# A convolution layer's preparation, merged and spread over other engines

**Profiler page.** One profiled execution on the slowest core, in us unless ns is written; L12 is line 12 of the kernel. 1 busy time (PEld: TensorE's weight loads), 2 busy tenths in 40 slices (PEclk: granted clock), 3 DMA queues, 4 the chain that ended last, 5 costly groups with the idle time before them and its releaser, 6 DMA issues. The chain is left out here.

```text
span 4133.8 us, 110095 instructions
## 1 busy us (share of the span) xinstructions
PE 3305.9 (80%) x44204; PEld 2598.6 (63%) x44204; DVE 2532.7 (61%) x4215; ACT 1739.2 (42%) x2820; POOL 1845.0 (45%) x810
## 2 busy tenths in 40 slices
PE   3669999994749999998388787888888556788887
PEld 1259999993329999997144444444444446677776
DVE  4257667675247676675178767777778464454554
ACT  0456666662256666664233333233332112233332
POOL 1047667673017676764133333333333057733333
PEclk9779999997859999999588888888988559999999
DMA  3134444445214444446920000000000444433333
GB/s 139 55 72 102 104 104 102 95 101 161 101 41 94 101 104 102 101 91 168 211 58 17 17 32 17 32 17 17 32 17 22 173 167 94 93 57 56 58 59 48
DMA packets 136493, 334.30 MB, mean 81 GB/s; under 512 B 26160, under 2 KB 92080, under 8 KB 118320
## 3 DMA queue, kind: packets, MB, share of 16 engines
q1 hardware_dynamic: 86304, 245.52, 23.4%
q0 software_dynamic: 31200, 52.78, 6.2%
q10 hardware_dynamic: 18480, 28.75, 2.9%
HBM read 187.12 MB, written 89.91 MB: 67 GB/s over the span
## 5 line engine op out<-in xcount | busy, mean ns | idle before, releaser
L570 POOL TENSOR_SCALAR sa_hy<-sa_hy 128x2048 f32<-128x2048 f32 x66 | 502.4, 7612 | 385.1 <-ACT sa_hy L670 385.1
L1076 POOL TENSOR_TENSOR at_pair<-at_q,at_v 128x1024 f32<-128x1024 f32 (+15 forms) x256 | 355.6, 1392 | 708.1 <-PE at_paired L1246 708.0
L600 PE MATMUL sa_out<-sa_A,cl_v_table 128*128 128x128 f32 x4224 | 526.8, 281 | 2.7 <-DVE sa_A L774 2.7
L600 PEld LDWEIGHTS sa_out<-sa_A,cl_v_table 128*128 128x128 f32 x4224 | 489.8, 193 | 16.4 <-DVE sa_A L774 3.1
L647 PE MATMUL sa_pairs<-sa_hx_own,sa_ahy 128*64 128x128 f32 x8192 | 497.8, 274 | 0.0
L774 DVE COPY sa_A<-sa_pairs 128x1024 f32<-128x1024 f32 x256 | 313.6, 1225 | 264.0 <-PE sa_pairs L647 264.0
L647 PEld LDWEIGHTS sa_pairs<-sa_hx_own,sa_ahy 128*64 128x64 f32 x8192 | 443.2, 137 | 0.0
L1704 POOL DMA_INDIRECT out<-ffn_res,ffn_xt x142 | 240.9, 1697 | 367.6 <-DMA out<-ffn_res,ffn_xt 296.3
L658 ACT COPY sa_scores<-sa_singles 128x512 f32<-128x512 f32 x528 | 281.3, 586 | 213.8 <-PE sa_singles L594 213.8
L567 POOL TENSOR_TENSOR sa_hx<-sa_ramp,cl_where 128x2048 f32<-128x2048 f32 x66 | 239.0, 3621 | 251.2 <-DMA sa_minus_y<-in_minus_y 187.6
L619 PE MATMUL sa_singles<-sa_scores,sa_hy_t 128*64 128x64 f32 x8192 | 288.2, 228 | 28.6 <-issue 17.6
(11 more groups left out here) (305 smaller groups left out, 5817.5 us busy)
## 6 DMA issues: line engine op xcount, KB each, us to landing
sa_wy<-rows_y SPq DMA_DIRECT2D x136, 512.0 KB, 6.4
sa_hx_own<-sa_hx SPq DMA_DIRECT2D x264, 256.0 KB, 4.5
slots<-in_c_empty ACTq DMA_DIRECT2D x1, 18815.0 KB, 107.8
ffn_xt<-slots SPq DMA_DIRECT2D x142, 132.5 KB, 2.1
ffn_all_w<-in_f_experts ACTq DMA_DIRECT2D x2, 4632.0 KB, 19.1
gn_x<-in_x_in SPq DMA_DIRECT2D x4, 2048.0 KB, 14.9
fe_x<-in_x_in SPq DMA_DIRECT2D x16, 512.0 KB, 3.5
base<-fe_base POOLq DMA_DIRECT2D x16, 512.0 KB, 2.9
```

Source lines behind the costliest of these rows:

```text
L570: return nc.gpsimd.tensor_scalar(buf, buf, 1.0, 1.0, ALU.min, ALU.subtract)
L600: mm = nc.tensor.matmul(out_ps[:, 0:P], v_table[:, x], A[:, x], start=(x == 0), stop=(x == HS - 1), skip_group_check=True)
L1076: nc.gpsimd.tensor_tensor(dst, q_part, v_part, ALU.mult).then_inc(pool_b.done(f"pair{i}"), 1)
```

**Old kernel.**

| | us |
|---|---|
| median of 3 runs | 4141.88 (4135.07 to 4143.65) |
| profiled execution, its own time | 4135.84 |
| its span in the trace | 4133.8 |

**Reference program.**

```python
high_up = resize(high_feature, (B, 256, 64, 64), 'bilinear')        # from 32x32
query_feature = conv1x1(concat([high_up, group_norm(x)]), W1, b1)   # 128 channels
value_feature = conv1x1(high_up, W2, b2)                            # 128 channels
q = conv1x1(query_feature, Wq, bq); k = conv1x1(value_feature, Wk, bk)
v = conv1x1(value_feature, Wv, bv); off = conv1x1(query_feature, Woff, boff)
# each of 4096 places: 32 points at (place + off), k and v sampled bilinearly there
attn = softmax(einsum('bnc,bnpc->bnp', q, k_s) / 4)
out = einsum('bnp,bnpc->bnc', attn, v_s)
x = x + relu(batch_norm(conv1x1(concat([out, high_up]), Wb)))
```

**Modification.** The statistics phase also resizes image one: ScalarE scales, GpSimd adds (and VectorE adds the last half after the statistics). Its loads of x come in eight pieces through four buffers. `features_phase` and `tables_phase` become one `prep_phase`, in which each chunk's q and k are projected and split while the next chunk's features are computed; x, base and the constants of both are loaded through double buffers. In the prep phase of image one GpSimd resizes image two and writes it to device memory, from where the prep phase of image two reads it by chunks; there is no resize phase any more. In the opening of the sampling, ScalarE takes the query and the eight scores first and the rows (`wy`) last, the constants are loaded once in the statistics phase, and VectorE waits for the first `hat_y` only where it is read. `end_split`, `begin_split` and `take_off` hold the same operations as the loops before. The diff, cut:

```diff
-def norm_phase(nc, x_dram, group_mean, gamma, beta, rmean, rvar, gn, bn):
+def norm_phase(nc, x_dram, w, gn, bn, up, small, where, q_parts):
...
-        x_sb = sb("x", [P, BATCH * CHUNKS, HALVES, CHUNK])
+        x_sb = sb("x", [P, 8, HALVES, CHUNK])
...
         def _(sp):
-            for i in range(4):
-                sp.dma_start(x_sb[:, 4 * i:4 * i + 4], x_dram[4 * i:4 * i + 4].rearrange("c p k n -> p c k n")).then_inc(parts[i].sem, 16)
-            sp.dma_start(avg[:], group_mean).then_inc(ready, 16)
-            for i, src in enumerate((gamma, beta, rmean, rvar)):
-                sp.dma_start(par[:, i], src).then_inc(ready, 16)
+            for h in range(HALVES):
+                sp.dma_start(high[h][:], w["high"][0, :, h].rearrange("p (y x) -> p y x", x=S)).then_inc(high_loaded[h], 16)
+            for i in range(8):
+                if i >= 4:
+                    sp.wait_ge(dve_t.sem, dve_t.upto(0, f"stats{4 * (i - 4) + 3}"))
+                two = x_sb[:, 2 * (i % 4):2 * (i % 4) + 2]
+                sp.dma_start(two, x_dram[2 * i:2 * i + 2].rearrange("c p k n -> p c k n")).then_inc(parts[i], 16)
+                if i == 3:
+                    sp.dma_start(avg[:], w["gmean"]).then_inc(ready, 16)
+                    for k, src in enumerate((gamma, beta, rmean, rvar)):
+                        sp.dma_start(par[:, k], src).then_inc(ready, 16)
+                    for dst, src in small:
+                        sp.dma_start(dst[:], src).then_inc(ready, 16)
...
+            nc.gpsimd.memset(where[:, :, ROWPAIRS * CELLS:], 0.0).then_inc(cleared, 1)
+            nc.gpsimd.memset(q_parts[:, TOKENS:], 0.0).then_inc(cleared, 1)
+            for h in range(HALVES):
+                pool.wait_ge(act_t.sem, act_t.upto(0, f"r{h}"))
+                nc.gpsimd.tensor_tensor(wide[h][:, :, :, 0], q[h][:, :, 0:S], r[h][:], ALU.add).then_inc(pool_t.done(f"even{h}"), 1)
+                nc.gpsimd.tensor_tensor(wide[h][:, :, :, 1], q[h][:, :, 2:], r[h][:], ALU.add).then_inc(pool_t.done(f"odd{h}"), 1)
+            pool.wait_ge(act_t.sem, act_t.upto(0, "tr0"))
+            rows = up[:, 0].rearrange("p (y e x) -> p y e x", e=2, x=SIDE)
+            nc.gpsimd.tensor_tensor(rows[:, :, 0], tall_q[0][:, 0:S], tall_r[0][:], ALU.add).then_inc(pool_t.done("rows_even"), 1)
+            nc.gpsimd.tensor_tensor(rows[:, :, 1], tall_q[0][:, 2:], tall_r[0][:], ALU.add).then_inc(pool_t.done("rows_odd"), 1)
+            pool.wait_ge(pool_t.sem, pool_t.upto(0, "rows_odd"))
+            pool.wait_ge(cleared, 2)
...
             act_t.credit(act)
+            def scaled(step, dst, src, factor):
+                nc.scalar.activation(dst, src, ACT.Identity, scale=factor).then_inc(act_t.done(step), 1)
+            for h in range(HALVES):
+                act.wait_ge(high_loaded[h], 16)
+                scaled(f"q{h}", q[h][:, :, 1:S + 1], high[h][:], 0.25)
+                scaled(f"left{h}", q[h][:, :, 0:1], high[h][:, :, 0:1], 0.25)
+                scaled(f"right{h}", q[h][:, :, S + 1:], high[h][:, :, S - 1:], 0.25)
+                scaled(f"r{h}", r[h][:], high[h][:], 0.75)
+            for h in range(HALVES):
+                act.wait_ge(pool_t.sem, pool_t.upto(0, f"odd{h}"))
+                src = wide[h][:].rearrange("p y x e -> p y (x e)")
+                scaled(f"tq{h}", tall_q[h][:, 1:S + 1], src, 0.25)
+                scaled(f"top{h}", tall_q[h][:, 0:1], src[:, 0:1], 0.25)
+                scaled(f"bottom{h}", tall_q[h][:, S + 1:], src[:, S - 1:], 0.25)
+                scaled(f"tr{h}", tall_r[h][:], src, 0.75)
...
+            rows = up[:, 1].rearrange("p (y e x) -> p y e x", e=2, x=SIDE)
+            v.wait_ge(act_t.sem, act_t.upto(0, "tr1"))
+            nc.vector.tensor_tensor(rows[:, :, 0], tall_q[1][:, 0:S], tall_r[1][:], ALU.add).then_inc(dve_t.done("rows_even"), 1)
+            nc.vector.tensor_tensor(rows[:, :, 1], tall_q[1][:, 2:], tall_r[1][:], ALU.add).then_inc(dve_t.done("rows_odd"), 1)
...
+def prep_phase(nc, b, x_dram, base_dram, resized_dram, w, gn, up, qf, vf, q_parts, k_parts, v_table, where, rows_y):
...
+        splits = [f"{n}{c}" for c in range(CHUNKS) for n in "kq"]
...
+            def load(c):
+                sp.dma_start(x_sb[:, c % 2], x_dram[b * CHUNKS + c]).then_inc(x_loads[c % 2], 16)
+            def load_up(c):
+                if not resident:
+                    sp.dma_start(up_ch[:, c % 2], resized_dram[:, :, c * CHUNK:(c + 1) * CHUNK]).then_inc(up_loads[c % 2], 16)
+            load_up(0)
+            for dst, src in consts[:6]:
                 sp.dma_start(dst[:], src).then_inc(ready, 16)
+            load(0)
+            for dst, src in consts[6:]:
+                sp.dma_start(dst[:], src).then_inc(ready, 16)
+            load_up(1)
+            load(1)
+            for dst, src in late:
+                sp.dma_start(dst[:], src).then_inc(ready_late, 16)
+            for c in range(CHUNKS):
+                sp.wait_ge(dve_t.sem, dve_t.upto(0, f"base{c}"))
+                sp.dma_start(base_dram[b * CHUNKS + c], base[:, c % 2]).then_inc(stores[c % 2], 16)
+                if c + 2 < CHUNKS:
+                    sp.wait_ge(act_t.sem, act_t.upto(0, f"gn1_{c}"))
+                    load(c + 2)
+                    sp.wait_ge(pe_t.sem, pe_t.upto(0, f"qf{c}"))
+                    load_up(c + 2)
...
+        if resident:
+            @block.gpsimd
+            def _(pool):
+                pool_t.credit(pool)
...
+                for h in range(HALVES):
+                    own()
+                    pool.dma_start(high[:], w["high"][1, :, h].rearrange("p (y x) -> p y x", x=S)).then_inc(high_loaded, 16)
+                    pool.wait_ge(high_loaded, 16 * (h + 1))
+                    scaled(f"quarter{h}", quarter[:, :, 1:S + 1], high[:], 0.25)
+                    scaled(f"left{h}", quarter[:, :, 0:1], high[:, :, 0:1], 0.25)
+                    scaled(f"right{h}", quarter[:, :, S + 1:], high[:, :, S - 1:], 0.25)
+                    scaled(f"rest{h}", rest[:], high[:], 0.75)
+                    own()
+                    sum_of(f"even{h}", wide[:, :, :, 0], quarter[:, :, 0:S], rest[:])
+                    sum_of(f"odd{h}", wide[:, :, :, 1], quarter[:, :, 2:], rest[:])
+                    own()
+                    src = wide[:].rearrange("p y x e -> p y (x e)")
+                    scaled(f"tq{h}", tall_q[:, 1:S + 1], src, 0.25)
+                    scaled(f"top{h}", tall_q[:, 0:1], src[:, 0:1], 0.25)
+                    scaled(f"bottom{h}", tall_q[:, S + 1:], src[:, S - 1:], 0.25)
+                    scaled(f"tr{h}", tall_r[:], src, 0.75)
+                    own()
+                    if h:
+                        pool.wait_ge(up_stored, 16)
+                    rows = next_up[:].rearrange("p (y e x) -> p y e x", e=2, x=SIDE)
+                    sum_of(f"rows_even{h}", rows[:, :, 0], tall_q[:, 0:S], tall_r[:])
+                    sum_of(f"rows_odd{h}", rows[:, :, 1], tall_q[:, 2:], tall_r[:])
+                    own()
+                    pool.dma_start(resized_dram[:, h], next_up[:]).then_inc(up_stored, 16)
+                pool.wait_ge(up_stored, 32)
...
+            def split(name):
...
-                    last = groups[i - 4]
-                    if last[0] in "qk":
-                        pe.wait_ge(act_t.sem, act_t.upto(0, f"whole_{last}"))
-                    else:
-                        pe.wait_ge(dve_t.sem, dve_t.upto(0, last))
-                if kind in "qk":
-                    src = qf if kind == "q" else vf
-                    mm = nc.tensor.matmul(dst, (wq if kind == "q" else wk)[:], src[:, n * CHUNK:(n + 1) * CHUNK], start=True, stop=True)
-                elif kind == "v":
+                    pe.wait_ge(act_t.sem, act_t.upto(0, f"whole_{splits[i - 4]}"))
+                c = int(name[1:])
+                if name[0] == "k":
+                    pe.wait_ge(dve_t.sem, dve_t.upto(0, f"vf{c}"))
+                else:
+                    pe.wait_ge(act_t.sem, act_t.upto(0, f"qf{c}"))
+                nc.tensor.matmul(ring[:, i % 4], (wk if name[0] == "k" else wq)[:], (vf if name[0] == "k" else qf)[:, c * CHUNK:(c + 1) * CHUNK],
+                                 start=True, stop=True).then_inc(pe_t.done(name), 1)
+            for c in range(CHUNKS):
+                if resident:
+                    u = [up[:, k, c * CHUNK:(c + 1) * CHUNK] for k in range(HALVES)]
+                else:
+                    u = [up_ch[:, c % 2, k] for k in range(HALVES)]
+                    pe.wait_ge(up_loads[c % 2], 16 * (c // 2 + 1))
+                if c:
+                    pe.wait_ge(dve_t.sem, dve_t.upto(0, f"vf{c - 1}"))
+                for k in range(HALVES):
+                    mm = nc.tensor.matmul(ps[:, 1], w2[:, k], u[k], start=(k == 0), stop=(k == 1))
+                mm.then_inc(pe_t.done(f"vf{c}"), 1)
+                if c:
+                    split(f"q{c - 1}")
+                    pe.wait_ge(dve_t.sem, dve_t.upto(0, f"base{c - 1}"))
```

(235 more changed lines are left out.)

143 lines of the change are left out of this document (18 added, 125 removed).

**Forecast.** Features were taken as bound by TensorE, tables by the ScalarE-VectorE split chain, merged chunks by TensorE. Terms -97 -21 -30 -20 = -168, with a few us taken off for stalls, gave 3978 us, 8 in 10 between 3955 and 4015.

**Effect.** Faster: a run takes 3.3% less time than it did.

The kernel takes 3995.43 us (median of 4 runs, 3989.07 to 4003.7) for 4140.05 us before (4 runs): ratio 0.9667, 95% interval 0.965 to 0.9684, some 145 us less. The profiled execution took 3996.56 us, its span is 3994.8 for 4133.8. TensorE's busy time went from 3305.9 to 3280.0 us and the mean granted clock from 0.892 to 0.908.

A forecast was written before the change was run, and what follows sets the result against it.

The forecast's parts named there:

- TensorE bounds a merged chunk, 12 matmuls at 0.88 us.: Merged prep phases: eight chunks take 84 us, bound by TensorE; with constants and tail 117 for 165.6 us, -97 in all.
- The resizes leave the path, -51.: Resize of image one overlaps the statistics loads, -21; that of image two leaves the path with its block, -30.
- GpSimd's resize of image two fits under the first prep phase, with only a few microseconds taken off for stalls.: First prep phase: GpSimd alone needs an estimated 100 us, just inside 117 us; a few us off for stalls between chained engines.
- its far rival, at +200 us: First prep phase: GpSimd and VectorE slow each other, resize takes three times 100 us, about 4180 us; chance of slower 0.02.
- What stops VectorE is the one running instruction of GpSimd.: Follow-up theory, first prep phase: subtractions wait for GpSimd's running instruction; with all cut under 1 us, stage 114 to 118 us.
- Transfers or a clock that falls by itself.: Follow-up rivals, first prep phase: transfers keep the stage at 121 us; or the clock falls by itself, gain at most 10 us.
- The opening of the sampling, ahead of its row pairs, -20.: Sampling opening: ScalarE's wait for zeroed buffers and VectorE's for hat_y go, next rows' load holds first softmax; -10 per image.

**Why the prediction was nearly right, and where it missed.**

It forecast 3978 us, between 3955 and 4015; measured were 3995.4 against 4140.1 before. The main cause of the gain is the merge of the splits with the features: with the splits alone put back behind the features the kernel took 4065.9 us where the kernel before took 4146.2 (ratio 0.981, for 0.9667 with the merge), and its two prep phases, which hold features, splits and tables, took 62.3 us more.

- **TensorE bounds a merged chunk, 12 matmuls at 0.88 us.** Right. Seven chunks of image two took 10.3 us each, its stage 114.3 us where 117 was forecast (-48.6 for -48). Of what both images gained in these stages, 77.3 us, 62.3 are the interleaving. The other 15.0 stay with the interleaving undone, when the stages took 153.8 and 155.2 us for 161.15 and 162.9 before; that constants load early and one phase boundary less is crossed may explain them, which no run separates.
- **The resizes leave the path, -51.** Right: -22.7 and -28.1.
- **GpSimd's resize of image two fits under the first prep phase, with only a few microseconds taken off for stalls.** This is the step that failed. It fitted: GpSimd was busy 66.31 us, less than the 100 estimated, in part because the 3.4 to 4.2 us for an add of 1024 elements had been read where VectorE's own two-operand adds ran beside it; without those it took 2.19 us. But it stopped VectorE, and the first prep phase took 132.5 us for 113.0 without GpSimd's work. The price is 19.5 us, and so the interleaving brought only 21.4 us in image one for 40.9 in image two. TensorE's busy time grew from 98.11 to 104.33 us, since it ran in part at the lower clock (0.95 over the stage, for 1.00), and the other 13.3 are idle. The prediction named this contention only as its far rival, at +200 us, and didn't price a small form of it. VectorE had 48 us of work in 113 and so looked free; but its subtractions are links of a chain that ScalarE runs in order, and one stretched by 4 us holds `qf`, and `qf` holds TensorE.
- **What stops VectorE is the one running instruction of GpSimd.** Shown: all six subtractions that met an add ended 0.54 us after it; with all of GpSimd's large instructions cut in pieces its work grew to 89.9 us and the phase shrank to 115.0. The Trainium skill, "SBUF — State Buffer", section "SBUF: two separate sides", says that a pair of ports common to GpSimd and to VectorE's instructions with two inputs in SBUF is locked for a whole instruction and that the loser blocks fully. For the adds this trace agrees, by the 0.54 us. For one-operand work VectorE is let in earlier: with copies in place of the adds a subtraction beside a copy that ran from 69.86 to 75.23 us took 2.19 us for 0.75 and ended at 74.04. In the change and three of its variants 18 subtractions were held by an uncut one-operand instruction of 2048 elements (5.36 to 5.68 us); they took 1.05 to 4.12 us, and all ended 1.18 to 1.19 us before it. So the wait is for a fixed point, some 1.9 us before the end that the profile gives, and not a slower rate. Four that began 0.84 to 1.33 us into one of 1024 elements (2.8 us) weren't held at all and took 0.75 us.
- **Transfers or a clock that falls by itself.** Excluded for the stage: with all of GpSimd's transfers kept and its work left out, every chunk took 10.3 us at a clock of 1.00, and the stage 113.0 us.
- **The opening of the sampling, ahead of its row pairs, -20.** Too high: -13.7 by the traces, and 13.8 us more with the former order of the opening alone put back. The mechanism was right: both images reach the first turn's transfer into `sa_hx_own` 7.0 us sooner, and the next rows' load holds the first softmax. The turn behind it took 25.7 us for 27.5 in image one, which makes 8.8 us for the 10 forecast, but 28.2 for 26.0 in image two, which leaves 4.9. That turn of image two took anything from 23.4 to 28.5 us in kernels whose opening is the same, so its length is no measure of the opening. Why it varies is open.

The terms sum to 77.3 + 50.8 + 13.7 = 141.8 us, less 2.7 for stages that weren't changed: the 139 us of the two traces.

**What to carry to other kernels.**

When a chain between two engines leaves a third half idle, interleave the chain with that third engine's next chunk; price the merged chunk by the engine with the most work, then look at every link for what may stretch it. Work that is moved onto GpSimd beneath a longer stage cost here what it held up on VectorE (19.5 us) and not its own time (66.3 us); where VectorE's two-operand instructions run beside it, cut GpSimd's instructions short (here to 0.4 to 1.2 us each), even at a third more work. Judge such a repair by its stage: some 17 us there were not separable in the whole time.

**What was not expected of the hardware.**

- The wait goes both ways. Lines of the resize of image one in the kernel before, with two-operand adds on both engines:

```profile
47.32 2.29 DVE L235 TENSOR_TENSOR resized<-up_tq,up_tt 128x2048 f32<-128x2048 f32 x1
...
48.26 3.39 POOL L208 TENSOR_TENSOR up_wide<-up_q,up_t 128x1024 f32<-128x1024 f32 x1
...
49.53 4.27 DVE L236 TENSOR_TENSOR resized<-up_tq,up_tt 128x2048 f32<-128x2048 f32 x1
...
51.60 4.24 POOL L209 TENSOR_TENSOR up_wide<-up_q,up_t 128x1024 f32<-128x1024 f32 x1
```

  VectorE's second add takes 4.27 us for 2.29 and ends 2.15 us after GpSimd's first, which is about its own time; GpSimd's two end 2.04 us after VectorE's. In the statistics phase of the kernel after, GpSimd's adds of 1024 elements took 2.19 us, also the three that ran beside VectorE's statistics, which read one input: those did not slow them.
- Idle times of 5.55 and 6.02 us of TensorE were followed by a chunk at a clock of 0.76 and 0.78, one of 3.20 us by 0.77, those of 1.78, 2.13 and 2.44 us by 1.00. At the lower clock the chunk's matmuls took 13.0 to 13.6 us for 10.3, so each such stall cost another 2.7 to 3.3 us behind it.
